# Moving GpSimd arithmetic to VectorE and reordering the per-chunk tails in a fused gated-attention and FFN kernel

**Trace summary.** One profiled execution on the slowest core, in us unless ns is written; L12 is line 12 of the kernel. 1 busy time (PEld: TensorE's weight loads), 2 busy tenths in 40 slices (PEclk: granted clock), 3 DMA queues, 4 the chain that ended last, 5 costly groups with the idle time before them and its releaser, 6 DMA issues.

```text
span 1978.6 us, 23005 instructions; the slowest of 8 cores (1969.6 to 1978.6 us)
## 1 busy us (share of the span) xinstructions
PE 1281.3 (65%) x8172; PEld 776.7 (39%) x8172; DVE 770.5 (39%) x1633; ACT 488.4 (25%) x1137; POOL 188.0 (10%) x304
## 2 busy tenths in 40 slices
PE   1406584857758585775858577585857758585774
PEld 1203352534435253443525344352534435253442
DVE  2233424344342434435243443424344352434433
ACT  1102232322223232222223122232322222232221
POOL 1001101001110100111100011101001111000100
PEclk9757696868869586786959678695867869586786
DMA  5760000000000000000000000000000000000000
GB/s 161 249 234 22 11 12 32 11 22 22 22 22 1 32 12 22 22 22 22 2 31 11 22 22 22 19 4 32 12 22 22 22 22 2 32 11 22 22 1 22
DMA packets 19137, 65.78 MB, mean 33 GB/s; under 512 B 2256, under 2 KB 3664, under 8 KB 19024
## 3 DMA queue, kind: packets, MB, share of 16 engines
q0 software_dynamic: 12736, 47.19, 6.9%
q1 hardware_dynamic: 6288, 17.12, 2.5%
HBM read 47.52 MB, written 16.78 MB: 32 GB/s over the span
## 4 chain that ended last, share of the span: by engine, by line
PE 49%; DVE 17%; ACT 10%; issue 9%; POOL 7%; DMA 5%; DVEq 1%; POOLq 0%; ACTq 0%; SPq 0%
PE pB L166 15%; PE pA L166 15%; PE pC L166 8%; PE pF L166 4%; POOL xnT L517 4%; PE pT L171 3%; DVE o_bf L829 3%; PE pD L166 2%; ACT krelu L512 2%; POOL xn_bf L337 2%; DVE lnscr L298 2%; PE pE L166 2%; ACT xn_bf L875 2%; ACT t_l L658 2%; DVE Bm_sb L706 1%
## 5 line engine op out<-in xcount | busy, mean ns | idle before, releaser
L490 DVE CAST l_hi<-t_l 128x512 bf16<-128x512 f32 x16 | 6.8, 428 | 364.7 <-ACT t_l L486 364.7
L658 ACT ACTIVATE t_l<-t_e,t_linv 128x64 f32<-128x64 f32 x128 | 34.2, 338 | 447.4 <-DVE t_linv L641 447.4
L166 PE MATMUL pC<-wo_sb,xn_bf 128*128 128x512 bf16 x256 | 111.1, 612 | 28.3 <-ACT xn_bf L875 28.3
L517 POOL TENSOR_TENSOR xnT<-krelu 128x512 bf16<-128x512 bf16 x64 | 72.9, 1139 | 557.2 <-ACT krelu L512 557.2
L166 PE MATMUL pD<-v_sb,spp 128*64 128x256 bf16 x64 | 19.4, 406 | 138.9 <-DVE o_bf L829 138.9
L166 PE MATMUL pA<-wvt_sb,xnT 128*128 128x512 bf16 x256 | 76.0, 450 | 47.0 <-POOL xnT L517 46.6
L166 PE MATMUL pA<-wrt_sb,fstage 128*128 128x512 bf16 x256 | 61.9, 386 | 68.4 <-DVE xtail L457 68.4
L171 PE MATMUL pT<-identb_sb,xn_bf 128*128 128x128 bf16 x256 | 32.4, 307 | 113.6 <-POOL xn_bf L337 108.5
L904 POOL DMA_DIRECT2D out<-ob x32 | 18.5, 580 | 873.0 <-DVE ob L894 856.7
L166 PE MATMUL pF<-wo_sb,xn_bf 128*128 128x512 bf16 x256 | 77.6, 458 | 0.0
L166 PE MATMUL pA<-xnT,wq_sb 128*128 128x256 bf16 x512 | 62.7, 277 | 19.3 <-DVE wq_sb L259 13.4
(11 more groups left out here) (163 smaller groups left out, 2640.3 us busy)
## 6 DMA issues: line engine op xcount, KB each, us to landing
out<-ob POOLq DMA_DIRECT2D x32, 512.0 KB, 2.9
xb<-x POOLq DMA_DIRECT2D x30, 512.0 KB, 4.4
stage<-wq POOLq DMA_DIRECT2D x2, 1024.0 KB, 8.9
fstage<-wq SPq DMA_DIRECT2D x2, 1024.0 KB, 8.7
fstage<-wk SPq DMA_DIRECT2D x2, 1024.0 KB, 7.0
stage<-wk POOLq DMA_DIRECT2D x2, 1024.0 KB, 6.4
fstage<-wv SPq DMA_DIRECT2D x2, 1024.0 KB, 6.4
stage<-wv POOLq DMA_DIRECT2D x2, 1024.0 KB, 7.1
```

The costliest lines, as they stand in the source:

```text
L166: e.matmul(out=o, lhsT=l, rhs=r, start=st, stop=sp),
L490: em("vector", lambda e: e.tensor_copy(out=l_hi[:], in_=t_l[:]), waits=[("S", l_all), ("T", scT_free[0])])
L517: em("gpsimd", lambda e, i2=i2: e.tensor_tensor(out=kact[:, (i2 - 1) * 256:(i2 + 1) * 256], in0=krelu[:], in1=krelu[:], op=ALU.mult), wait ...
L658: em("scalar", lambda e, h=h: e.activation(out=sm_e[:, h * 64:(h + 1) * 64], in_=sm_lg[:, h * 64:(h + 1) * 64], func=AF.Exp, scale=SCALE, ...
```

**Timings so far.**

- time, median of 3: 1978.73 us (1978.47 to 1983.38)
- profiled execution, its own time: 1980.12 us
- its span, slowest core: 1978.6 us
- PE / PEld busy: 1281.3 us (65%) / 776.7 us (39%)
- DVE / ACT / POOL busy: 770.5 us (39%) / 488.4 us (25%) / 188.0 us (10%)
- mean granted TensorE clock, the eight cores: 0.761 to 0.763
- one pass (from 1050.0 to 1166.0 us): 116.0 us
- VectorE, cast of a 128x512 fp32 tile to bf16 (L490): 428 ns

**Computes.**

```python
# x: [8, 4096, 1024]; H = 4 heads, K = V = 256, M = 64 slots
xn = layernorm(x)
q, k, v = swish(xn @ Wq), swish(xn @ Wk), xn @ Wv        # per head
f = log_sigmoid(xn @ Wf) / 8;  s = 1 - exp(f)
# for each t:
hk = hk * exp(f_t)[None, :] + k_t[:, None] * s_t[None, :]
p = softmax((q_t * K ** -0.5) @ hk)
hv = hv * exp(f_t)[:, None] + s_t[:, None] * v_t[None, :]
o_t = p @ hv
# after the recurrence:
attn = (o * rsqrt(mean(o * o, -1) + 1e-5) * g_norm_w) @ Wo
xp = shift_by_one_row(xn)
xr, xk = mu_r * xn + (1 - mu_r) * xp, mu_k * xn + (1 - mu_k) * xp
ffn = sigmoid(xr @ W_r.T) * (square(relu(xk @ W_k.T)) @ W_v.T)
out = x + attn + ffn
```

**Patch.** The squares of the relu, the layer-norm's scalar steps and its normalisation are issued on VectorE instead of GpSimd, and the semaphore of GpSimd goes. The tail is cut in two. Its first half (`emit_R_tail_a`) copies o from PSUM to `o_bf` in bf16 on ScalarE, then issues the hv state matmuls and their update, and after that the squares (now from the bf16 copy, into the relu's buffer), the norm and the scaling of `o_bf` in place. The second half (`emit_R_tail_b`) has the transposes of o, `wo`, the sum and the store. In the pass loop the second chunk's `emit_R_hb` now stands between the halves of the first chunk's tail, and the second chunk's first half stands after the layer-norm and before its transposes. 

```diff
--- before.py
+++ after.py
@@ -118,6 +118,7 @@
         c_eps = sb("c_eps", [128, 1], F32)
         c_one = sb("c_one", [128, 1], F32)
         o_bf = sb("o_bf", [128, 1024], BF16)
+        sqs = krelu
         xn_bf = sb("xn_bf", [128, 2048], BF16)
         oT_sb = xn_bf
         spp = sb("spp", [128, 256], BF16)
@@ -138,7 +139,7 @@
         pT = ps("pT", [128, 1024], BF16)
         pT2 = ps("pT2", [128, 1024], BF16)
 
-        sem_names = ("XIN", "XIN2", "WIN", "WIN2", "WC", "OUT0", "OUT1", "T", "V", "S", "G")
+        sem_names = ("XIN", "XIN2", "WIN", "WIN2", "WC", "OUT0", "OUT1", "T", "V", "S")
         sems = {n: es.enter_context(nc.semaphore(n)) for n in sem_names}
         blk = es.enter_context(nc.Block())
 
@@ -281,7 +282,7 @@
             return bank
         pC_free = [0]
         scT_free = [0]
-        krelu_free = [("G", 0)]
+        krelu_free = [0]
         obf_free = [0]
         xnbf_free = [0]
         kactT_free = [0]
@@ -304,29 +305,29 @@
                    waits=[xi, ("T", xnbf_free[0])] if j == 0 else [xi], inc="S")
             sq_done = val("S")
             for j in (0, 1):
+                c = 2 * sc + j
                 co = 4 * j
-                em("gpsimd", lambda e, co=co: e.tensor_scalar_mul(
+                em("vector", lambda e, co=co: e.tensor_scalar_mul(
                     out=lnscr[:, co + 1:co + 2], in0=lnscr[:, co:co + 1],
                     scalar1=-1.0 / 1024.0),
-                   waits=[("S", sq_done), ("V", val("V")), ("G", val("G"))], inc="G")
-                em("gpsimd", lambda e, co=co: e.tensor_scalar_mul(
+                   waits=[("S", sq_done), ("V", val("V"))] if j == 0 else ())
+                em("vector", lambda e, co=co: e.tensor_scalar_mul(
                     out=lnscr[:, co + 2:co + 3], in0=lnscr[:, co + 2:co + 3],
-                    scalar1=1.0 / 1024.0), waits=[("G", val("G"))], inc="G")
-                em("gpsimd", lambda e, co=co: e.tensor_tensor(
+                    scalar1=1.0 / 1024.0))
+                em("vector", lambda e, co=co: e.tensor_tensor(
                     out=lnscr[:, co + 3:co + 4], in0=lnscr[:, co + 1:co + 2],
-                    in1=lnscr[:, co + 1:co + 2], op=ALU.mult),
-                   waits=[("G", val("G"))], inc="G")
-                em("gpsimd", lambda e, co=co: e.tensor_tensor(
+                    in1=lnscr[:, co + 1:co + 2], op=ALU.mult), waits=[("V", val("V"))])
+                em("vector", lambda e, co=co: e.tensor_tensor(
                     out=lnscr[:, co + 2:co + 3], in0=lnscr[:, co + 2:co + 3],
                     in1=lnscr[:, co + 3:co + 4], op=ALU.subtract),
-                   waits=[("G", val("G"))], inc="G")
-            var_done = val("G")
+                   waits=[("V", val("V"))], inc="V")
+            var_done = val("V")
             for j in (0, 1):
                 co = 4 * j
                 em("scalar", lambda e, co=co: e.activation(
                     out=lnscr[:, co + 2:co + 3], in_=lnscr[:, co + 2:co + 3],
                     func=AF.Ln, bias=c_eps[:, 0:1]),
-                   waits=[("G", var_done), ("V", cbias_done)] if j == 0 else ())
+                   waits=[("V", var_done), ("V", cbias_done)] if j == 0 else ())
                 em("scalar", lambda e, co=co: e.activation(
                     out=lnscr[:, co + 2:co + 3], in_=lnscr[:, co + 2:co + 3],
                     func=AF.Exp, scale=-0.5), waits=[("S", val("S"))], inc="S")
@@ -334,13 +335,13 @@
             for j in (0, 1):
                 c = 2 * sc + j
                 co = 4 * j
-                em("gpsimd", lambda e, c=c, j=j, co=co: e.tensor_scalar(
+                em("vector", lambda e, c=c, j=j, co=co: e.tensor_scalar(
                     out=xn_bf[:, j * 1024:(j + 1) * 1024], in0=xb[c % 2][:],
                     scalar1=lnscr[:, co + 1:co + 2], scalar2=lnscr[:, co + 2:co + 3],
                     op0=ALU.add, op1=ALU.mult),
-                   waits=[("S", rstd_done), ("T", xnbf_free[0]), ("G", val("G"))],
-                   inc="G")
-            xn_done = val("G")
+                   waits=([("S", rstd_done), ("T", xnbf_free[0]), ("V", val("V"))]
+                          if j == 0 else ()), inc="V")
+            xn_done = val("V")
             p0_state["xn_done"] = xn_done
             p0_state["scr_done"] = val("S")
 
@@ -351,7 +352,7 @@
                     bank = next_ptb()
                     for ii in range(4):
                         i = r * 4 + ii
-                        w = ([("G", xn_done), CONSTS] + bank_gates(bank)) if ii == 0 else ()
+                        w = ([("V", xn_done), CONSTS] + bank_gates(bank)) if ii == 0 else ()
                         tr(bank[:, ii * 128:(ii + 1) * 128],
                            xn_bf[:, j * 1024 + i * 128: j * 1024 + i * 128 + 128],
                            identb[:], waits=w, inc="T" if ii == 3 else None)
@@ -511,15 +512,15 @@
                     tdone = val("T")
                     em("scalar", lambda e, b=bank: e.activation(
                         out=krelu[:], in_=b[:, 0:512], func=AF.Relu),
-                       waits=[("T", tdone), krelu_free[0]], inc="S")
+                       waits=[("T", tdone), ("V", krelu_free[0])], inc="S")
                     sdone = val("S")
                     reader(bank, "S")
-                    em("gpsimd", lambda e, i2=i2: e.tensor_tensor(
+                    em("vector", lambda e, i2=i2: e.tensor_tensor(
                         out=kact[:, (i2 - 1) * 256:(i2 + 1) * 256], in0=krelu[:], in1=krelu[:],
                         op=ALU.mult),
-                       waits=[("S", sdone), ("T", f_done), ("G", val("G"))], inc="G")
-                    krelu_free[0] = ("G", val("G"))
-            kact_done = ("G", val("G"))
+                       waits=[("S", sdone), ("T", f_done)], inc="V")
+                    krelu_free[0] = val("V")
+            kact_done = val("V")
 
             for jj in range(2):
                 mm(pC[:, jj * 256:(jj + 1) * 256], utri[:], l_hi[:, jj * 256:(jj + 1) * 256],
@@ -551,7 +552,7 @@
                     for i2 in range(8):
                         w = []
                         if i2 == 0:
-                            w = [kact_done] + bank_gates(bank)
+                            w = [("V", kact_done)] + bank_gates(bank)
                         mm(bank[:, 0:512],
                            kact[:, i2 * 256 + jj * 128: i2 * 256 + jj * 128 + 128],
                            w_sb["wvt"][:, i2 * 1024 + h2 * 512: i2 * 1024 + h2 * 512 + 512],
@@ -788,52 +789,21 @@
 
             return st
 
-        def emit_R_tail(sc, j, st):
+        def emit_R_tail_a(sc, j, st):
             c, first, par = st["c"], st["first"], st["par"]
             oD_done, o_done = st["oD_done"], st["o_done"]
             spp_done, letc_done = st["spp_done"], st["letc_done"]
             rs4, v2_, v3_, sc4 = st["rs4"], st["v2_"], st["v3_"], st["sc4"]
 
-            for h in range(4):
-                bank = pD if h < 2 else pE
-                region = bank[:, (h % 2) * 256:(h % 2) * 256 + 256]
-                w = [("T", oD_done)] if h == 0 else ([("T", o_done)] if h == 2 else ())
-                if h == 0:
-                    w = w + [("T", obf_free[0])]
-                em("scalar", lambda e, r=region, h=h: e.activation(
-                    out=o_bf[:, h * 256:(h + 1) * 256], in_=r, func=AF.Square,
-                    accum_out=ssq[:, h:h + 1]),
-                   waits=w, inc="S" if h == 3 else None)
-            sq_done = val("S")
+            em("scalar", lambda e: e.copy(out=o_bf[:, 0:512], in_=pD[:, 0:512]),
+               waits=[("T", oD_done), ("T", obf_free[0])], inc="S")
             reader(pD, "S")
+            em("scalar", lambda e: e.copy(out=o_bf[:, 512:1024], in_=pE[:, 0:512]),
+               waits=[("T", o_done)], inc="S")
             reader(pE, "S")
+            ocp_done = val("S")
             em("vector", lambda e: e.tensor_tensor(out=v2_, in0=rs4, in1=rs4, op=ALU.mult),
                waits=[("V", val("V"))])
-            em("vector", lambda e: e.tensor_tensor(out=v3_, in0=ssq[:], in1=v2_, op=ALU.mult),
-               waits=[("S", sq_done), ("V", val("V"))], inc="V")
-            v3_done = val("V")
-            em("scalar", lambda e: e.activation(out=rstd4[:], in_=v3_, func=AF.Ln,
-                                                scale=1.0 / 256.0, bias=c_eps[:, 0:1]),
-               waits=[("V", v3_done)])
-            em("scalar", lambda e: e.activation(out=rstd4[:], in_=rstd4[:], func=AF.Exp,
-                                                scale=-0.5), waits=[("S", val("S"))], inc="S")
-            rstd_done = val("S")
-            em("vector", lambda e: e.tensor_tensor(out=sc4, in0=rstd4[:], in1=rs4,
-                                                   op=ALU.mult),
-               waits=[("S", rstd_done), ("V", val("V"))], inc="V")
-            obf_pair = []
-            for h in range(4):
-                bank = pD if h < 2 else pE
```

(57 more changed lines are left out.)

**Predicted.** TensorE waits between dense matmul stretches for short in-order chains on VectorE, ScalarE and GpSimd, which set the pass time. 1978.7 us minus 70 (squares) plus 28 (reordered tails and layer-norm) gave 1937 us, range 1908 to 1968.

**Outcome.** Run time went down by 2.1%.

| | before | after |
|---|---|---|
| time, median | 1979.49 us (8 runs) | 1937.65 us (8 runs, 1936.03 to 1940.74) |
| ratio | | 0.9789, 95% interval 0.9778 to 0.9800 |
| profiled execution, its own time | 1980.12 us | 1939.6 us |
| span, slowest core | 1978.6 us | 1938.1 us |
| mean granted TensorE clock | 0.761 to 0.763 | 0.751 to 0.754 |

The account below looks back on a forecast made before the run.

Parts of the forecast that it names:

- two terms: Squares on VectorE, 70 us won in all; order around the two tails, 28 us lost over 15 passes.
- the rest of the change: Order around the two tails with layer-norm on VectorE: 1.9 us net loss per pass, 28 us over 15 passes.
- The squares, forecast as 4.4 us per pass and 70 us in all: FFN squares moved from GpSimd to VectorE: value matmuls start sooner and run at full rate, about 4.4 us per pass.
- earlier start: FFN: four alternations of relu and square end about 2.8 us sooner, so the value matmuls can start.
- the full rate: Value matmuls: TensorE's pause shrinks from 3.0 to about 0.7 us, full rate lasts, another 1.4 to 1.8 us.
- The price of a square: FFN square: 1.05 us on GpSimd, estimated 0.45 us on VectorE from its 428 ns cast of the same shape.
- The half rate after the pause: First eight value matmuls after TensorE's pause run at half rate, 3.15 us against 1.73 us for a later eight.
- The rate as part of the gain: Value matmuls: a shorter TensorE pause keeps the full rate, giving 1.4 to 1.8 us of the 4.4 us per pass.
- The first projection later by 4.9 us: First output projection: the second chunk's o, spp and hk block, 6.5 us, now stands ahead; start about 4.9 us later.
- Between the projections 3 us won: End of first projection to start of second: 20.1 us falls to about 17 us with layer-norm on VectorE.
- The way to the other side: Half rate stays at value matmuls, VectorE's queue eats the recovery between projections: 4.9 us lost, 2.8 won, 2012 us; slower 0.11.

**Why the prediction was right in its sum and wrong in two terms.**

The main cause of the gain is the FFN squares on VectorE. With the squares alone moved, the kernel took 1939.2 us against 1978.62 us; the full change took 1937.65 us. The other parts of the change, without the squares, took 1993.02 us, 14 us slower than before; on top of the squares they come to nothing that these runs resolve (1.5 us, with overlapping intervals). The profiles say the same: up to the first key matmul of the FFN a core takes 156 to 168 us, differing from core to core in every run; from that matmul to the end the eight cores took 1810 to 1816 us before, 1771 to 1772 us with the squares alone and 1772 to 1776 us with the full change. So the rest of the change adds nothing to what the squares bring. The forecast was 1937 us. It came out by two terms that were each too large.

- **The squares, forecast as 4.4 us per pass and 70 us in all: mis-sized.** The forecast was 2.8 us of earlier start and up to 1.8 us by the full rate. The stage from the first key matmul to the mask fell from 22.12 to 18.85 us on the mean, 3.3 us, 52 us over 16 passes; with the squares alone moved the kernel gained 39.4 us. The price of a square was right (0.43 us for 0.45). Three things were missed. The value matmuls began about 2.3 us sooner and not 2.8, since the fourth relu then waits for its matmuls. The half rate after the pause was taken for every pass from one, but in 3 of 16 passes of the slowest core before the change (4 to 6 on the others) the same pause of 2.9 us was followed by the full rate; and the VectorE queue added a 0.44 us wait among the value groups. Last, some was given back: with the squares alone moved, the second projection took 1.1 us longer per pass (6.66 us for 5.55), its second half mostly at half rate (2.92 us where 1.73 us is the full rate's), 0.4 us of it made good at the first projection.
- **The rate as part of the gain: right, and shown by itself.** With thirteen idle-filling matmuls added in the pause of the kernel before, no value matmul began more than 0.05 us sooner, all 16 passes ran the value matmuls at full rate, and the time fell from 1979.36 to 1965.52 us: 13.8 us. That is about a third of what the squares bring. The rest goes with the earlier start, which no run shows by itself. The Trainium skill's page "TensorE: Matmul & The Clock Gate" (section "HAM oscillation — how this bites in real kernels") describes a kernel in which the waits between bursts of matmuls bring the clock down, so that each next burst starts slow; the trace agrees for 13 of the 16 passes before the change, with a granted clock of 0.57 over the first value group of such a pass, and not for the other three. What kept these at full rate is not shown here. The length of the pause alone does not settle it: with the layer-norm alone moved to VectorE, the pause was again 2.9 us and the clock stayed at 1.00 behind it in 10 of 16 passes.
- **The first projection later by 4.9 us: right.** Its weight loads began 11.9 us after the second chunk's `Bm_sb` where they began after 7.1 us, 4.8 us later; its last sum came 4.64 us later. The second chunk's o-to-hk block takes 6.5 us on TensorE ahead of it, and the norm's removal from that chain pays for only a part.
- **Between the projections 3 us won: right in kind, too small.** From one projection's last sum to the next one's the stage fell by 3.90 us. So the rest of the change loses about 0.7 us per pass (14 us measured in all without the squares) where 1.9 us and 28 us were forecast. On top of the squares even this goes: the full change has 5.1 us more than the squares alone up to the first projection's last sum, 4.9 us less from there to the second's (1.3 us of it the second projection itself, 5.41 us for 6.66), and the last pass, which has no layer-norm to wait for, ends 6 us shorter there (13.6 against 19.8 us).
- **The reordered tails need the layer-norm on VectorE.** With the tails alone reordered the kernel took 2023.46 us in the median and 2010.26 us at the fastest, against 1978.62 us: 4.3 us paid per pass ahead of the first projection, but GpSimd's slow scalar steps leave 1.9 us to win back. With the layer-norm alone on VectorE it took 1999.78 us in the median and 1992.65 us at the fastest: the second chunk's decay copy and `spp` queue behind the normalisation, TensorE idles 6.3 us for them where it idled 1.9 us before, and the stretch from the first projection's last sum to the start of the second grew from 19.85 to 20.66 us. Together, without the squares, they lost 14 us, about what the layer-norm alone lost: in the new order the layer-norm on VectorE shortens that stretch from 17.33 to 16.09 us. Neither part was run alone on top of the squares.
- **The way to the other side did not happen.** It had the half rate stay at the value matmuls; every pass after the change ran them at full rate.

That the two errors cancelled is luck: the squares were forecast 18 us too large by their own stage and 31 us by the run of the squares alone; the rest was forecast 14 us too costly by the run without the squares and about 30 us too costly on top of the squares. It is the 31 and the 30 that cancel.

**What to carry to other kernels.**

When a change bundles several moves, price them one by one and look for the one that empties a wait on the chain; here one operation moved to another engine brought as much as the whole change. Read a rate after a pause from all passes of the trace, not from one, and expect part of a stage's gain to come back where the next wide matmuls start after other waits. Moving work onto an in-order engine is worth what the queue behind it can bear: the same layer-norm on VectorE lengthened the stretch between the two projections by 0.8 us per pass where critical small instructions stood behind it, and shortened it by 1.2 us once they had been issued earlier.

**What the runs showed of the hardware.**

The product of a 128x512 bf16 SBUF tile with itself took 1.05 to 1.47 us on GpSimd and 0.43 us on VectorE. The Trainium skill's "GPSIMD Engine Reference" (4.1 Engine selection) calls GpSimd about two times slower for elementwise operations of two inputs; here it is 2.4 to 3.4 times, and the measurement decides. Before the change the granted clock fell at the value matmuls in 13 of 16 passes of the slowest core, and in 12 of these it still read 1.00 all through the pause and fell 0.4 to 0.7 us after the matmuls had begun again. Useless matmuls in that pause of 2.9 us made the kernel 0.7% faster, since the matmuls behind the pause ran at 2.4 GHz in all passes; and a stage that saved 3.3 us per pass lost about half a microsecond net in later stages that the change did not touch.
